# Five buffers instead of three for the gathered rows of a mixture-of-experts stage, and another order of GpSimd's issues

### Which function is being tuned?

```python
x = layernorm(h0)                            # 1216 x 256; h0: the rows from the stages before
assign = argmax(x @ centroids.T, axis=1)     # one of 8 experts for each token
z = layernorm(x) * ln_g[e] + ln_b[e]         # e = assign, per token
g = relu(z @ w1[e].T + b1[e])                # 256 -> 1024
y = g @ w2[e].T + b2[e]                      # 1024 -> 256
out = h0 + x + alpha * y                     # alpha: one number per token, sigmoid of its affinity
```

### What was edited?

The gathered rows get five buffers instead of three, so five gathers are issued before the loop, ahead of the first columns. In the loop GpSimd issues columns t+3, then gather t+5, then scatter t. The transposed rows `zT` go from three buffers to two. Nothing else is changed.

```diff
+ROWS_RING = 5
...
-        rows = sb("rows", [P, RING, ROW])
-        zT = sb("zT", [P, RING, KD, P])
+        rows = sb("rows", [P, ROWS_RING, ROW])
+        zT = sb("zT", [P, 2, KD, P])
...
             def gather(t):
 
-                if above_zero(t - RING + 1):
-                    pool.wait_ge(s_y, t - RING + 1)
+                if t >= ROWS_RING:
+                    pool.wait_ge(s_y, t - ROWS_RING + 1)
                 nc.gpsimd.indirect_dma_start(
-                    rows[:, t % RING, :], None, rows_dram[:, :],
-                    bass.IndirectOffsetOnAxis(ap=gather_all[:, t:t + 1], axis=0)).then_inc(s_gather[t % RING], 16)
+                    rows[:, t % ROWS_RING, :], None, rows_dram[:, :],
+                    bass.IndirectOffsetOnAxis(ap=gather_all[:, t:t + 1], axis=0)).then_inc(s_gather[t % ROWS_RING], 16)
 
             pool.wait_ge(s_route, 1)
-            for t in range(RING):
+            for t in range(ROWS_RING):
                 gather(t)
...
             for t in range(SLOT_TILES):
                 pool.wait_ge(s_y, t + 1)
+                if t + RING < SLOT_TILES:
+                    columns(t + RING)
+                if t + ROWS_RING < SLOT_TILES:
+                    gather(t + ROWS_RING)
                 nc.gpsimd.indirect_dma_start(
                     out, bass.IndirectOffsetOnAxis(ap=scatter_all[:, t:t + 1], axis=0), yout[:, t % RING, :], None,
                     bounds_check=TOKENS - 1, oob_is_err=False).then_inc(s_scatter[t % RING], 16)
-                if t + RING < SLOT_TILES:
-                    gather(t + RING)
-                    columns(t + RING)
```

More of the change, by code:

```diff
@@ L310, in attention_tower @@
         s_expert = sem("tile_experts_ready")
-        s_gather = [sem(f"rows_gathered_{n}") for n in range(RING)]
+        s_gather = [sem(f"rows_gathered_{n}") for n in range(ROWS_RING)]
         s_scatter = [sem(f"rows_scattered_{n}") for n in range(RING)]
@@ L894, in zn_turn @@
             def zn_turn(t):
-                u = t % RING
-                pe.wait_ge(s_gather[u], 16 * (t // RING + 1))
+                u = t % ROWS_RING
+                pe.wait_ge(s_gather[u], 16 * (t // ROWS_RING + 1))
                 if t > 0:
@@ L916, in up @@
                                                    w1_cur[:, w, k, m * P + lo:m * P + lo + WIN],
-                                                   zT[:, t % RING, k, w * WIN:(w + 1) * WIN],
+                                                   zT[:, t % 2, k, w * WIN:(w + 1) * WIN],
                                                    start=k == 0, stop=k == KD - 1)
@@ L1246, in z_out @@
                         ins = nc.vector.tensor_scalar(
-                            zT[:, u, k, w * WIN:(w + 1) * WIN], p_zT[:, k * P + w * WIN:k * P + (w + 1) * WIN],
+                            zT[:, t % 2, k, w * WIN:(w + 1) * WIN], p_zT[:, k * P + w * WIN:k * P + (w + 1) * WIN],
                             cur[:, u, w, k:k + 1], cur[:, u, w, KD + k:KD + k + 1], ALU.mult, ALU.add)
@@ L1263, in finish @@
             def finish(t):
-                u = t % RING
+                u, r = t % RING, t % ROWS_RING
                 dve.wait_ge(s_y1, t + 1)
@@ L1268, in finish @@
                     dve.wait_ge(s_scatter[u], 16 * (t // RING))
-                nc.vector.scalar_tensor_tensor(yout[:, u, :], y1[:, :], rows[:, u, 2 * D:2 * D + 1],
-                                               rows[:, u, D:2 * D], ALU.mult, ALU.add).then_inc(s_y, 1)
+                nc.vector.scalar_tensor_tensor(yout[:, u, :], y1[:, :], rows[:, r, 2 * D:2 * D + 1],
+                                               rows[:, r, D:2 * D], ALU.mult, ALU.add).then_inc(s_y, 1)
             dve.wait_ge(s_w, 16 * 2 * EXPERTS)
```

### What does the profiler show before the change?

One profiled execution on the slowest core, in us unless ns is written; L12 is line 12 of the kernel. 1 busy time (PEld: TensorE's weight loads), 2 busy tenths in 40 slices (PEclk: granted clock), 3 DMA queues, 4 the chain that ended last, 5 costly groups with the idle time before them and its releaser, 6 DMA issues.

```text
span 429.6 us, 9106 instructions
## 1 busy us (share of the span) xinstructions
PE 297.7 (69%) x3349; PEld 230.4 (54%) x3349; DVE 220.5 (51%) x496; ACT 109.7 (26%) x408; POOL 166.6 (39%) x268
## 2 busy tenths in 40 slices
PE   1659676793959776766872417967677977788673
PEld 0547465673748564655662316845456754566451
DVE  2354455774655656566461676645454533554331
ACT  1313331322323241323030103513333203331130
POOL 4134727655473928375542321022233113330211
PEclk9988896988887896969595556989888667876696
DMA  7303562627262663611010411011111011100100
GB/s 221 108 5 96 186 195 88 237 88 240 60 240 67 226 179 118 221 69 54 33 41 26 146 37 53 2 39 40 39 35 32 7 35 39 35 16 23 39 8 3
DMA packets 13612, 36.76 MB, mean 86 GB/s; under 512 B 1796, under 2 KB 7383, under 8 KB 11400
## 3 DMA queue, kind: packets, MB, share of 16 engines
q10 hardware_dynamic: 2736, 17.88, 12.1%
q1 hardware_dynamic: 9176, 13.68, 10.3%
q0 software_dynamic: 1664, 4.71, 3.7%
HBM read 31.21 MB, written 5.52 MB: 85 GB/s over the span
## 4 chain that ended last, share of the span: by engine, by line
PE 40%; DMA 34%; POOL 8%; DVE 5%; ACT 5%; issue 4%; SPq 2%; POOLq 1%; DVEq 0%; ACTq 0%
DMA vstack<-value_rows 14%; PE ps L915 12%; PE ps L929 10%; DMA rows<-token_rows,gather_all 9%; DMA value_rows<-values 8%; PE ps L761 6%; DMA xin<-in_x 3%; PE ps L741 3%; POOL kblk L416 3%; ACT hidT L690 2%; PE ps L718 2%; POOL vblk L446 2%; PE ps L901 2%; POOL rstd L405 1%; PE ps L794 1%
## 5 line engine op out<-in xcount | busy, mean ns | idle before, releaser
L690 ACT ACTIVATE hidT<-ps,cur 128x64 f32<-128x64 f32 x208 | 45.5, 331 | 123.8 <-PE ps L915 122.3
L761 PE MATMUL ps<-kblk,qT 128*114 128x304 f32 x128 | 54.6, 582 | 31.5 <-POOL kblk L416 30.9
L538 POOL DMA_INDIRECT out<-yout,scatter_all x13 | 17.8, 1371 | 126.7 <-DVE yout L1269 126.7
L929 PE MATMUL ps<-w_sb,hidT 128*64 x208 | 65.2, 472 | 2.4 <-DVE w_cur L1235 2.4
L932 PE MATMUL ps<-w_cur,hidT 128*64 128x256 f32 x208 | 65.2, 472 | 0.0
L915 PEld LDWEIGHTS ps<-zT,w_cur 128*64 128x64 f32 x1664 | 60.3, 158 | 4.4 <-issue 4.1
L915 PE MATMUL ps<-zT,w_cur 128*64 128x64 f32 x1664 | 59.7, 242 | 0.2 <-ACT hidT L690 0.2
L761 PEld LDWEIGHTS ps<-kblk,qT 128*114 128x114 f32 x128 | 28.6, 240 | 45.2 <-POOL kblk L416 20.3
L416 POOL TENSOR_TENSOR kblk<-kT,tab 128x304 f32<-128x304 f32 x64 | 45.1, 733 | 5.7 <-ACT kT L582 5.7
L563 ACT ACTIVATE xT<-ps,ln 128x108 f32<-128x108 f32 x66 | 23.2, 445 | 89.4 <-PE ps L707 84.4
L929 PEld LDWEIGHTS ps<-w_sb,hidT 128*64 128x64 f32 x208 | 32.5, 167 | 23.8 <-issue 16.2
(11 more groups left out here) (107 smaller groups left out, 420.5 us busy)
## 6 DMA issues: line engine op xcount, KB each, us to landing
w_sb<-in_w ACTq DMA_DIRECT2D x16, 1024.0 KB, 8.0
vstack<-value_rows SPq DMA_DIRECT2D x33, 114.0 KB
xin<-in_x SPq DMA_DIRECT2D x10, 324.0 KB
token_rows<-rowbuf SPq DMA_DIRECT2D x10, 231.6 KB
value_rows<-values SPq DMA_DIRECT2D x11, 114.0 KB
b_sb<-in_expert_b SPq DMA_DIRECT2D x1, 1024.0 KB, 6.2
tokw<-in_tok_w ACTq DMA_DIRECT2D x1, 768.0 KB, 6.2
wqk_sb<-in_wqk SPq DMA_DIRECT2D x1, 512.0 KB
```

The lines of the kernel that those rows point to most:

```text
L690: nc.scalar.activation(hidT[:, t % 2, k, w * WIN:(w + 1) * WIN], p_hid[w][:, k * WIN:(k + 1) * WIN], ACT.Relu, bias=cur[:, t % RING, w, 2 ...
L761: ins = nc.tensor.matmul(p_s[:, ch, :], qT[:, ch, i * TT:(i + 1) * TT], kblk[:, ch, i, :, :].rearrange("p a k -> p (a k)"), start=i == 0, ...
L929: nc.tensor.matmul(p_down[t % 2][0:WIN, :], hidT[:, t % 2, k, 0:WIN], w2_sb[:, bass.ds(e, 1), k, :].rearrange("p e n -> p (e n)"), start=k ...
```

### How long did it take before?

| what | before |
|---|---|
| time, median of 3 runs | 429.73 us (428.91 to 432.74) |
| the profiled execution: its time / its span | 431.35 / 429.6 us |
| TensorE matmul busy | 297.7 us, 69% |
| VectorE / GpSimd / ScalarE busy | 220.5 / 166.6 / 109.7 us |
| share of the gathers (`rows<-token_rows,gather_all`) in the chain that ended last | 9% of the span |
| granted TensorE clock, 291.0 to 302.4 us | 1.00 |
| granted TensorE clock, 341.5 to 355.1 us (one turn) | 0.75 |
| VectorE / GpSimd busy, 341.5 to 355.1 us | 6.08 / 3.43 us |

### Faster or slower?

Change in run time: -12.9%.

The kernel with the change takes 375.69 us (median of 4 runs, 373.08 to 387.56) against 431.24 us for the kernel before; the ratio is 0.871, with a 95% interval of 0.862 to 0.880. The ratio is taken from the fast runs, without the longest time of either kernel (387.56 us after, 437.92 us before). The profiled execution took 375.02 us, with a span of 373.2 us. The forecast was 377 us, from 371 to 387.

The account below looks back on a forecast made before the run. TensorE was taken to set the pace in the expert stage, held up once per turn by a gather. 429.7 - 55 + 3.5 - 2 gave about 376, stated as 377 us, 8 times in 10 between 371 and 387.

Parts of the forecast that it names:

- the gather holds up TensorE: Expert stage, from pair 3 on: TensorE stands still once per turn for a gather landing 3.91 us after issue; five buffers remove this.
- How far ahead the gathers are issued: Expert-stage loop: with five buffers, gathers 3 and 4 issue at once and every later one about three turns ahead.
- the pause is paid twice: Expert stage: after the wait, second-layer matmuls come 0.42 us apart against 0.22, with granted clock 0.75 over a waiting turn.
- The turn without the wait: Expert stage: without waits a turn takes 7.74 us; VectorE's 6.1 us and GpSimd's 3.4 us of work should fit.
- The gain in the turns: The ten waiting turns of the expert stage: 132.7 us falls to 77.4 us, a gain of 55.
- The cost at the start: Before the first pair: two more gathers ahead of the first columns, 1.3 to 2.1 us each, lose about 3.5 us.
- The tail: Last turn of the expert stage: gives back about 2 us if the clock stays high.
- The way to a slower kernel: Expert stage: busy TensorE gets only the lower clock, turns near 15 us, about 450 us in all; chance of slower 0.02.

### Why was the prediction right?

The main cause of the 56 us is that, with five buffers, a gather is issued about two turns (15.5 us) before its rows are needed, and lands in 3.3 to 4.1 us. TensorE then no longer stands still for it once in each of ten turns. Those ten turns fell from 131.95 to 77.20 us. Five buffers with the old order of issues took 379.2 us, against 375.7 for the whole change; the new order with three buffers took 423.2 us, and in it TensorE still waited 31.0 us for gathers, against 31.9 before.

- **That the gather holds up TensorE** was right. The ten waits, 31.9 us in all, are gone after the change.
- **How far ahead the gathers are issued** was put at about three turns. It is two: the gather of pair 5 is issued at 281.03 us, and the transposes that need its rows start at 296.52 us. That changed nothing in the sum, since two turns are still far more than a gather takes to land.
- **That the pause is paid twice**, once as idle time and once as a lower clock behind it, was right, and is shown: with the pause of the old kernel filled by extra matmuls that do nothing useful, its ten turns took 113.5 us at a granted clock of 1.00 (2.4 GHz throughout) instead of 131.95 at 0.80 (a mixture of 2.4 and 1.2 GHz). So 18.5 us of the gain came with the clock kept up, and 36.3 us are the pause that was left. Of the 18.5 us, 5.0 are gathers that landed sooner in that run; whether through the clock is not shown. The clock's own share is thus, by estimate, 13.5 to 18.5 us. The Trainium skill, page "TensorE: Matmul & The Clock Gate", section "HAM oscillation — how this bites in real kernels", describes the same loss: matmul bursts that each wait for a DMA can start each time at the half clock. This case agrees: the granted clock was 0.80 over the turns with the pause and 1.00 with the pause filled.
- **The turn without the wait**, read off a turn of the old kernel in which nothing waited (7.74 us), was right: ten turns took 77.20 us, 7.72 each. The gain in the turns was put at 55 us and came to 54.8. VectorE, with 59.3 us of work in those 77.2, did not hold TensorE up.
- **The cost at the start**, two more gathers ahead of the first columns, was put at about 3.5 us. The stretch from the first gather to pair 2's first-layer matmuls grew by 2.9 us; the two gathers came 1.25 us apart, at the short end of the 1.3 to 2.1 us read from the old ones.
- **The tail**, from the last pair's first layer on, was to give back 2 us by the higher clock and gave 2.3 (20.45 us instead of 22.78).
- **What the sum left out.** The order of issues had no term of its own. Columns ahead of gather and scatter are worth 3.0 us: with five buffers and the columns last, the ten turns took 80.21 us, since VectorE waited for the columns in eight of them and TensorE behind it in four. In the kernel before, with turns of 13.2 us, VectorE waited for no columns in these turns. The stages ahead of the first gather also ran 2.3 us shorter in the trace after, which the change does not touch. So that much of the closeness to 377 us is luck; the times of the kernel before alone lie between 420.8 and 440.4 us.
- **The way to a slower kernel**, that TensorE would be granted only the lower clock once it was busy throughout, did not come: the clock was 1.00 over the ten turns.

Left open is why the clock fell in some waiting turns and not in others. The new order with three buffers had nearly the same waits as the old one, yet a granted clock of 0.85 instead of 0.80 and turns that were 6.5 us shorter in all. Whether four buffers would do as well was not run. An estimate from the numbers above: with four, a gather would be issued one turn, about 7.7 us, before its rows are needed, which is still more than the 4.1 us that the slowest gather after the change took to land.

### What carries over to other kernels?

When a ring of buffers ties the issue of a transfer to the end of the work on an older buffer, compare the moment of issue plus the time to landing with the moment of use; one buffer more moves the issue a whole turn ahead, while another order of the issuing engine may only exchange one thing ahead of it for another. A pause of TensorE can cost more than its length, so look at the spacing of the matmuls behind it; a turn of the same trace that did not wait gives the price without it. And once the turns are short, look again at what comes last in the queues of the other engines.

### What did the runs show of the hardware?

The length of a pause did not tell whether the clock fell. From the timeline of TensorE in the run with the new order and three buffers:

```profile
346.88 0.66 PE L901 MATMUL ps<-tab,rows 128*128 128x128 f32 x2 [2.27 <-DMA rows<-token_rows,gather_all]
350.66 3.90 PE L915 MATMUL ps<-zT,w_cur 128*64 128x64 f32 x128
...
372.32 0.44 PE L901 MATMUL ps<-tab,rows 128*128 128x128 f32 x2 [3.25 <-DMA rows<-token_rows,gather_all]
374.47 3.90 PE L915 MATMUL ps<-zT,w_cur 128*64 128x64 f32 x128
```

Behind a pause of 2.27 us the transposes and the half second layer took 350.66 - 346.88 = 3.78 us, behind one of 3.25 us only 2.15 us.

GpSimd's small column copies took longer while VectorE copied weights. After the change two of them take 0.47 and 1.12 us, beside two VectorE copies of weights that run one behind the other from 278.30 to 280.83 us:

```profile
278.30 2.53 DVE L1228 COPY w_cur<-w_sb 128x2048 f32 x2
...
279.10 0.47 POOL L531 COPY cur<-cols_sb 128x12 f32 x1 [18.81 <-ACT hidT L692]
279.76 1.12 POOL L531 COPY cur<-cols_sb 128x12 f32 x1 [0.20 <-issue]
281.03 0.98 POOL L514 DMA_INDIRECT rows<-token_rows,gather_all  x1
```

With the old order, where the columns came after those copies of VectorE, a pair of them took 0.33 us, as in the kernel before:

```profile
344.92 0.33 POOL L530 COPY cur<-cols_sb 128x12 f32 x2
```

The second column copy after the change ends at 280.88 us, just behind VectorE's. The Trainium skill, page "SBUF — State Buffer", section "SBUF: two separate sides", says that a pair of ports is an exclusive lock between VectorE, when it works in a two-port mode, and GpSimd, so that the one that comes second waits; it counts fp32 copies within SBUF, as these of the weights are, among the two-port ones. The times of these copies agree with it.
